# Attention over two layers: items written out, the transpose of the maxima moved, and the second layer's scores and values regrouped

**Profile.** The page is one execution under the profiler, slowest core; times in us unless marked ns, Lnnn a source line. Parts: engine busy times, 40 slices in busy tenths (PEclk is TensorE's granted clock), DMA queues, the critical chain, the costliest instruction groups (busy, mean ns, idle before and its releaser), DMA issues.

```text
span 847.6 us, 21867 instructions
## 1 busy us (share of the span) xinstructions
PE 798.0 (94%) x5952; PEld 420.1 (50%) x5952; DVE 616.8 (73%) x1569; ACT 534.1 (63%) x1099; POOL 310.5 (37%) x789
## 2 busy tenths in 40 slices
PE   5999999779999989999899999999999999999996
PEld 3666766424454544555354545454444444444342
DVE  5444444578888877888788888877777777787771
ACT  2444443336777766677567767777777777777774
POOL 1222222225446453554456464523233232323221
PEclk9999999969999998999999999999999999999999
DMA  8999999953243432334333431334232232332310
GB/s 243 319 316 295 301 314 340 324 173 97 73 124 99 130 107 80 105 105 122 101 112 98 139 98 51 98 89 106 69 86 83 70 85 70 85 85 70 85 30 26
DMA packets 94329, 114.46 MB, mean 135 GB/s; under 512 B 8348, under 2 KB 73884, under 8 KB 94236
## 3 DMA queue, kind: packets, MB, share of 16 engines
q1 hardware_dynamic: 94260, 113.72, 44.9%
HBM read 59.80 MB, written 49.96 MB: 130 GB/s over the span
## 4 chain that ended last, share of the span: by engine, by line
PE 68%; issue 17%; DMA 5%; SPq 3%; POOL 3%; DVE 2%; ACT 2%; POOLq 0%; DVEq 0%; ACTq 0%
PE pv_bank L758 19%; PE by_key L740 19%; PE by_query L707 15%; PE by_key L745 6%; DMA qs<-mrow 5%; POOL probs L482 3%; PE pv_bank L768 2%; PE misc L796 2%; SPq L351 1%; PE by_key L775 1%; DVE probs L1105 1%; PE misc L787 1%; PE misc L814 1%; PE misc L815 1%; ACT probs L936 1%
## 5 line engine op out<-in xcount | busy, mean ns | idle before, releaser
L936 ACT ACTIVATE probs<-by_key 128x512 f32<-128x512 f32 x440 | 252.5, 590 | 35.9 <-PE by_key L740 32.6
L740 PE MATMUL by_key<-qs,ks 120*128 120x256 bf16 x1280 | 241.2, 276 | 25.8 <-DMA qs<-mrow 13.9
L707 PE MATMUL by_query<-ks,qs 96*128 96x512 bf16 x640 | 215.1, 388 | 3.9 <-DVE mx L1076 3.7
L758 PE MATMUL pv_bank<-probs,vtile 128*32 128x256 f32 x2560 | 197.5, 392 | 2.8 <-ACT probs L936 1.2
L740 PEld LDWEIGHTS by_key<-qs,ks 120*128 120x128 bf16 x1280 | 98.5, 98 | 197.1 <-ACT probs L936 51.1
L936 ACT ACTIVATE probs<-probs 128x512 f32<-128x512 f32 x200 | 116.9, 622 | 90.7 <-DVE probs L1105 90.7
L1079 DVE TENSOR_REDUCE mx<-by_query 128x2 f32<-128x870 f32 x160 | 168.9, 1056 | 0.0
L1068 DVE TENSOR_REDUCE mx<-by_query 128x2 f32<-128x154 f32 x320 | 100.7, 315 | 65.4 <-PE by_query L707 62.8
L525 POOL TENSOR_TENSOR weighed<-weighed,mask_sb 128x64 f32<-128x64 f32 x80 | 23.4, 293 | 306.7 <-DVE weighed L1089 306.7
L758 PEld LDWEIGHTS pv_bank<-probs,vtile 128*32 128x32 f32 x2560 | 55.4, 108 | 89.0 <-issue 74.2
L1076 DVE CUSTOM_DVE_ANT_0 fused<-by_query,ctx_sb 128x435 bf16<-128x435 f32 x160 | 92.0, 605 | 0.0
(11 more groups left out here) (117 smaller groups left out, 941.1 us busy)
## 6 DMA issues: line engine op xcount, KB each, us to landing
ks<-k_stack SPq DMA_DIRECT2D x80, 288.0 KB
k_stack<-probs SPq DMA_DIRECT2D x48, 384.0 KB, 4.4
qs<-q_stack SPq DMA_DIRECT2D x80, 144.0 KB
sem_k_dram<-probs SPq DMA_DIRECT2D x16, 512.0 KB, 4.6
sem_k<-sem_k_dram SPq DMA_DIRECT2D x12, 512.0 KB, 4.9
k_stack<-probs SPq DMA_DIRECT2D x48, 96.0 KB, 3.5
q_stack<-probs SPq DMA_DIRECT2D x24, 192.0 KB, 2.3
q_stack<-q_parts SPq DMA_DIRECT2D x24, 192.0 KB, 2.8
```

The source lines that it names most:

```text
L707: mm = pe.matmul(by_query_bank[j % 2][:, t, :], qs[0:MROW, g, j, t * P:(t + 1) * P], ks[0:MROW, g, j, :], start=True, stop=True)
L740: mm = pe.matmul(o[:, c * S:(c + 1) * S], ks[0:KROWS, g, j, k * P:(k + 1) * P], qs[0:KROWS, g, j, :], start=(not here or c == 0), stop=not ...
L758: mm = pe.matmul(pv_bank[VW * j:VW * (j + 1), 0:S], vtile[:, g, c, j, :], probs[:, (HG * g + j) % RING, c * S:(c + 1) * S], start=(c == 0) ...
L936: act.activation(place, src, ACT.Exp, scale=SCALE).then_inc(probs_ready.sem, 1)
```

**Timings so far.**

| what | value |
|---|---|
| median of 3 runs | 847.88 us (846.98 to 849.23) |
| the profiled execution: time, span | 849.34 us, 847.6 us |
| busy TensorE / VectorE / ScalarE / GpSimd | 94% / 73% / 63% / 37% |
| chain that ended last | TensorE 68%, issue 17%, DMA 5% |
| TensorE `by_key` from 120 rows | 1280 matmuls, mean 276 ns |
| TensorE values, `pv_bank` | 2560 matmuls, mean 392 ns |
| ScalarE exponential of 128x512 from `by_key` | 440, mean 590 ns |
| VectorE maximum of 128x870 (second layer) | 160, mean 1056 ns |

**Reference program.**

```python
# layer 0
text_out = softmax(q_h @ k_h.T * scale) @ v_h
text_probs = softmax(q @ k_text.T * scale)
sem = (text_probs @ text) @ ip.T * scale
ip_probs = softmax(q_h @ ip_k_h.T * scale + 0.5 * sem) * spatial_mask
out = (text_out + ip_probs @ ip_v_h) @ Wout + bout + x
# layer 1, on that output as x
out = (softmax(q @ k.T * s) @ v + softmax(q @ k_ip.T * s) @ v_ip) @ Wo.T + bo + x
```

**Modification.** The loops over the items become straight code on every engine. `TURN` goes from 10 to 6 in the first layer, so the maxima are transposed behind score half four and not six, and ScalarE's copy moves with it. In the second layer `by_key` halves are issued two at a time, the value products in two bursts of 16 instead of four of 8, and for items 9 to 15 the maxima are transposed into `misc`, the bank of the output projection, with waits so that the two uses do not meet.

```diff
-TURN = (10, 6)
-BESIDE = ((0, 3, 3, 4, 8, 9, 12, 14), (0, 0, 5, 6, 9, 9, 13, 13))
+TURN = (6, 6)
+BY_KEY_AT = ((0, 2, 4, 6, 8, 10, 12, 14), (0, 0, 4, 4, 8, 8, 12, 12))
+BESIDE = ((0, 3, 3, 4, 8, 9, 12, 14), (1, 1, 5, 5, 9, 9, 13, 13))
-PE_PV = ((3, 7, 10, 11), (3, 4, 7, 9))
+PE_PV = ((3, 6, 7, 11), (2, 2, 10, 10))
-ACT_TAKE, ACT_COPY, ACT_HI = ((9, 4), (10, 8), 15)
-DVE_WEIGH, DVE_FINISH, DVE_REST = ((15, 10), 1, 15)
+ACT_TAKE, ACT_COPY, ACT_HI = ((6, 6), (10, 10), 15)
+DVE_WEIGH, DVE_FINISH, DVE_REST = ((15, 13), 1, 15)
...
-        turned_max = by_key_bank[0][:, 0:S // 2].bitcast(BF16)
...
-                for layer in range(LAYERS):
-                    n0 = layer * B
-                    item(n0, layer, 0)
-                    if layer == 0:
-                        with eng.Fori(0, (B - 2) // 2) as pair:
-                            item(pair * 2 + 1, layer, 1)
-                            item(pair * 2 + 2, layer, 0)
-                    else:
-                        with eng.Fori(n0 + 1, n0 + B - 1) as n:
-                            item(n, layer, 0)
-                    item(n0 + B - 1, layer, 1)
+                for n in range(ITEMS):
+                    item(n, n // B, n % 2)
...
+        def beside_scores(n):
+            return n > B
+
+        def turned_max(n):
+            bank = misc if beside_scores(n) else by_key_bank[0]
+            return bank[:, 0:S // 2].bitcast(BF16)
...
-                if i == TURN[layer] // 2 + 1 and turned:
+                if i == TURN[layer] // 2 + 1 and turned and not beside_scores(n):
                     pe.wait_ge(m_row_out.sem, m_row_out.at(n, g + 2))
...
-            def turn_max(n, g):
+            def turn_max(n, g, during):
                 pe.wait_ge(m_split.sem, m_split.at(n, 4 * (g + 1)))
                 pe.wait_ge(m_row_out.sem, m_row_out.at(n, g))
+                if beside_scores(during):
+                    pe.wait_ge(y_ready.sem, y_ready.at(during - 1, 1 if g == 3 else 0))
+                    pe.wait_ge(q1_rest.sem, q1_rest.at(B - 1, 1))
...
             def turn_o(n, layer):
                 pe.wait_ge(joined.sem, joined.at(n, 2 * NG))
+                if beside_scores(n + 1) and n < ITEMS - 1:
+                    pe.wait_ge(m_row_out.sem, m_row_out.at(n + 1, 3))
...
-                        if at % 2 == 0:
-                            by_key(n, layer, g, at // 2, slot, turned=not (final and g == NG - 1))
+                        for i in range(HALVES):
+                            if BY_KEY_AT[layer][i] == at:
+                                by_key(n, layer, g, i, slot, turned=not (final and g == NG - 1))
                         if at == TURN[layer] and not (final and g == NG - 1):
-                            bank_read(n, layer, g, at // 2 + 1)
+                            if not beside_scores(n):
+                                bank_read(n, layer, g, at // 2 + 1)
```

More of the change, by code:

```diff
@@ L769, in turn_values @@
                 mm.then_inc(values_ready.sem, 1)
-            def turn_max(n, g):
+            def turn_max(n, g, during):
                 pe.wait_ge(m_split.sem, m_split.at(n, 4 * (g + 1)))
                 pe.wait_ge(m_row_out.sem, m_row_out.at(n, g))
+                if beside_scores(during):
+                    pe.wait_ge(y_ready.sem, y_ready.at(during - 1, 1 if g == 3 else 0))
+                    pe.wait_ge(q1_rest.sem, q1_rest.at(B - 1, 1))
                 for t in range(QT):
-                    mm = pe.transpose(turned_max[:, t * P:(t + 1) * P], mpart_wide[:, t * MR:t * MR + P], id_b[:, :])
+                    mm = pe.transpose(turned_max(during)[:, t * P:(t + 1) * P], mpart_wide[:, t * MR:t * MR + P], id_b[:, :])
                 mm.then_inc(m_turned.sem, 1)
@@ L825, in _ @@
                 if i == 3:
-                    turn_max(0, 0)
+                    turn_max(0, 0, 0)
             def item(n, layer, slot):
@@ L835, in item @@
                     for at in range(STEPS):
-                        if at % 2 == 0:
-                            by_key(n, layer, g, at // 2, slot, turned=not (final and g == NG - 1))
+                        for i in range(HALVES):
+                            if BY_KEY_AT[layer][i] == at:
+                                by_key(n, layer, g, i, slot, turned=not (final and g == NG - 1))
                         if at == TURN[layer] and not (final and g == NG - 1):
-                            bank_read(n, layer, g, at // 2 + 1)
+                            if not beside_scores(n):
+                                bank_read(n, layer, g, at // 2 + 1)
                             if g < NG - 1:
-                                turn_max(n, g + 1)
+                                turn_max(n, g + 1, n)
                             else:
-                                turn_max(n + 1, 0)
+                                turn_max(n + 1, 0, n)
                         if at == PE_TURN_VALUES[layer] and before:
@@ L944, in copy_scores, with take_m_rows @@
                                ACT.Copy).then_inc(s_copied.sem, 1)
-            def take_m_rows(n, g):
+            def take_m_rows(n, g, during):
                 act.wait_ge(m_turned.sem, m_turned.at(n, g + 1))
                 act.wait_ge(m_row_in.sem, m_row_in.at(n, g))
-                act.activation(mrow[:, :], turned_max[0:MR, :], ACT.Copy).then_inc(m_row_out.sem, 1)
+                act.activation(mrow[:, :], turned_max(during)[0:MR, :], ACT.Copy).then_inc(m_row_out.sem, 1)
             def copy_pv(n, g):
@@ L961, in take_oT @@
                         .then_inc(oT_ready.sem, 1)
-            take_m_rows(0, 0)
+            take_m_rows(0, 0, 0)
             for s in (*unit_stored, sem_k32_stored, sem_k_stored):
@@ L979, in item @@
                         if at == ACT_TAKE[layer] and g < NG - 1:
-                            take_m_rows(n, g + 1)
+                            take_m_rows(n, g + 1, n)
                         elif at == ACT_TAKE[layer] and not (edge and n == ITEMS - 1):
-                            take_m_rows(n + 1, 0)
+                            take_m_rows(n + 1, 0, n)
                         if at == ACT_COPY[layer] and g > 0:
```

**Outcome.** New time over old: 0.9916, so faster.

The median is 841.85 us (840.83 to 842.15, 4 runs) against 848.56 us of before, measured beside it; the ratio is 0.9916 with a 95% interval of 0.9894 to 0.9937. The kernel is 6.7 us faster; 17 us were forecast. The time lies near the slow end of the stated range of 817 to 843 us.

A forecast was written before the change was run, and what follows sets the result against it. TensorE was taken to set the pace through both attention layers, except at the first layer's two back edges. Gains of 10 + 5 + 2 = 17 us gave a forecast of 831 us, with a range of 817 to 843.

The forecast's parts named there:

- back edges: First layer's loop: writing the items out saves 4 us of standstill and 1 us of slow clock per edge, about 10 us.
- earlier transpose: First layer: maxima's row leaves about 2 us earlier; half of TensorE's 9.6 us of transfer waits is counted, 5 us gained.
- The second layer: Second layer: bursts, pairs, the maxima's other bank and the output's turn together were counted as 2 us gained.
- fewer and longer bursts of value products: Second layer: merging bursts of 8 into 16 and saving two entries gains some 19 us over 40 groups.
- score halves issued in pairs: Second layer: pairs refill both score banks at once and wait on exponentials, returning about 0.5 us a group, 20 us.
- transposing the maxima into the bank of the output projection: Second layer: releasing the first score bank saves a few us; turning the output behind the row's copy costs about as much.

**Why the prediction was right in direction and wrong in size.**

The kernel became 6.7 us faster (848.56 to 841.85 us), where 17 us were forecast in three terms: 10 us from the loop's back edges (the jumps from a loop's end to its start), 5 us from the earlier transpose of the maxima in the first layer, 2 us from the second layer. The middle term failed, and its sign was wrong. Written-out items alone give 9.7 us. The second layer's new order gives about 2 us more. The first layer's new order takes back 5.0 us: with it alone put back, the kernel takes 836.8 us (834.3 to 837.6) and not 841.9 us (840.8 to 842.2). That is the main cause of the missing time.

**The back edges: right.** The forecast was 4 us of standstill and 1 us of slow clock for each of two edges; the sum held, the split into the two was not tested. The kernel before with its items written out, and nothing else, takes 838.62 us instead of 848.29 us, the median of before over that set of runs. In the trace of before the two items with an edge are 5.5 and 4.0 us longer than their neighbours. The 3.0 us of ScalarE that nothing in the profile explained, and the drop of TensorE's granted clock to 0.71, a mean over 10 us, are gone with the jump: written out, the same 10 us have a clock of 1.00. The Trainium skill says, on the page "Runtime: NRT & Kernel Launch", section "Instruction fetch mechanics", that a taken branch whose target is not in the engine's small window of instructions must fetch it before it goes on. The standstill at the jump of the two-item loop, 2.96 us of ScalarE at the first, fits that, but no run shows that fetching was what took the time. The trace shows no such gap at the second layer's loop of one item, whose items are 35.9 to 36.2 us long in the kernel before and 35.9 us written out; why the two loops differ stays open.

**The earlier transpose: wrong, and the main cause of the missing time.** The step that failed was to count half of TensorE's waits for the maxima's transfer (9.6 us in the first layer) as time to be gained because VectorE is close behind, and to put at nothing what the moved work costs where it now stands: the transpose itself, and a burst of 16 value products (TensorE's multiplication of the weights with the values) that went with it, which the forecast did not price. The waits were slack, and the move lengthened a stretch that TensorE paces.

A group of the first layer is a chain of two legs, and the engine that sets the pace changes between them. The marks are VectorE's adds to the scores (`probs<-by_key`): one for score half 2, and a double one for halves 6 and 7, of the halves 0 to 7. Here is a group with the first layer's order of before (written-out items, second layer as changed); each row has its start and duration, and in brackets the idle time and what ended it:

```profile
260.92 0.39 PE L739 MATMUL by_key<-qs,ks 120*128 120x256 bf16 x2
...
261.35 0.69 DVE L1112 TENSOR_TENSOR probs<-by_key,wv_sb 128x512 f32<-128x512 f32 x1 [0.35 <-PE by_key L739]
...
263.39 0.38 PE L739 MATMUL by_key<-qs,ks 120*128 120x256 bf16 x2
...
264.07 0.12 PEld L778 LDWEIGHTS by_key<-id_b,mpart 128*128 128x128 bf16 x2 [0.27 <-ACT probs L950]
264.08 0.29 PE L778 MATMUL by_key<-id_b,mpart 128*128 128x128 bf16 x2
...
265.30 0.39 PE L739 MATMUL by_key<-qs,ks 120*128 120x256 bf16 x2
...
265.73 1.29 DVE L1112 TENSOR_TENSOR probs<-by_key,wv_sb 128x512 f32<-128x512 f32 x2 [0.58 <-PE by_key L739]
...
267.05 0.39 PE L739 MATMUL by_key<-qs,ks 120*128 120x256 bf16 x2 [0.49 <-DVE probs L1112]
...
268.58 0.29 DVE L1096 TENSOR_TENSOR weighed<-pv_bank,inv 128x128 f32<-128x128 f32 x1
...
270.04 0.69 DVE L1112 TENSOR_TENSOR probs<-by_key,sem_k 128x512 f32<-128x512 f32 x1 [0.42 <-issue]
```

The same group of the whole change:

```profile
262.71 0.39 PE L739 MATMUL by_key<-qs,ks 120*128 120x256 bf16 x2
...
263.14 0.69 DVE L1112 TENSOR_TENSOR probs<-by_key,wv_sb 128x512 f32<-128x512 f32 x1 [0.35 <-PE by_key L739]
263.16 0.38 PE L739 MATMUL by_key<-qs,ks 120*128 120x256 bf16 x2
...
263.99 0.13 PEld L778 LDWEIGHTS by_key<-id_b,mpart 128*128 128x128 bf16 x2 [0.42 <-DVE probs L1112]
264.02 0.27 PE L778 MATMUL by_key<-id_b,mpart 128*128 128x128 bf16 x2
...
265.28 0.11 PEld L739 LDWEIGHTS by_key<-qs,ks 120*128 120x128 bf16 x2 [0.48 <-ACT mrow L956]
...
267.30 0.39 PE L739 MATMUL by_key<-qs,ks 120*128 120x256 bf16 x2
...
267.73 1.29 DVE L1112 TENSOR_TENSOR probs<-by_key,wv_sb 128x512 f32<-128x512 f32 x2 [0.20 <-PE by_key L739]
...
270.58 0.29 DVE L1096 TENSOR_TENSOR weighed<-pv_bank,inv 128x128 f32<-128x128 f32 x1
...
272.04 0.69 DVE L1112 TENSOR_TENSOR probs<-by_key,sem_k 128x512 f32<-128x512 f32 x1 [0.41 <-issue]
```

In the first leg, from the single add to the double one, VectorE ends up waiting for half 6, and half 6 comes where TensorE's fixed order puts it: this leg is TensorE's. In the second leg VectorE goes without a gap from the double add through maxima and reciprocals to the output's weighing (`weighed`), 268.58 - 265.73 = 2.85 us and 270.58 - 267.73 = 2.85 us, and TensorE has time to spare until its next value products, which by the program wait for `weighed` to have read their bank. Those 8 products and half 2 close the leg. Its pace up to the weighing is VectorE's. The wait for the transfer lay in the second leg, ahead of half 0. In the kernel before, one group had it, between a double add and the next single one:

```profile
266.93 1.29 DVE L1105 TENSOR_TENSOR probs<-by_key,wv_sb 128x512 f32<-128x512 f32 x2 [0.58 <-PE by_key L740]
...
268.13 0.31 DVE L1068 TENSOR_REDUCE mx<-by_query 128x2 f32<-128x154 f32 x1
...
268.43 0.39 PE L740 MATMUL by_key<-qs,ks 120*128 120x256 bf16 x2 [0.66 <-DMA qs<-mrow]
...
271.27 0.69 DVE L1105 TENSOR_TENSOR probs<-by_key,sem_k 128x512 f32<-128x512 f32 x1 [0.43 <-PE by_key L740]
```

That leg is 271.27 - 266.93 = 4.34 us; in the group of the whole change, without the wait, it is 272.04 - 267.73 = 4.31 us. The wait cost 0.03 us at most. The first leg grew, from 265.73 - 261.35 = 4.38 us to 267.73 - 263.14 = 4.59 us. The five pairs of legs of an item, in us from the same rows:

| kernel | first legs | second legs | item |
|---|---|---|---|
| first layer's order of before | 4.81, 4.38, 4.38, 4.31, 4.81 | 4.44, 5.08, 4.24, 4.31, 4.24 | 45.00 |
| whole change | 4.82, 4.60, 4.59, 4.60, 4.81 | 4.44, 5.07, 4.25, 4.31, 4.24 | 45.72 |
| transpose late, values early | 4.82, 4.37, 4.36, 4.30, 4.81 | 4.46, 5.07, 4.54, 4.50, 4.45 | 45.68 |
| transpose early, values late | 5.03 to 5.13 | 4.25 to 5.08 | 47.65 |

Between the first two rows the first legs grow by 0.7 us an item and the second legs not at all; the items grow by 0.7 us. Over the six items between the first layer's outputs that is 4.3 us, about what putting the order back gained (5.0 us by the medians). The two moves were also run one by one. With the values early and the transpose late the kernel took 840.8 us: the first legs are short again, but only 8 products and not 16 stand between the transpose and half 6. Half 0 follows the transpose by 2.97 us as in the old order, and so starts 1.76 us into the second leg instead of 267.05 - 265.73 = 1.32 us; that no longer fits, and three of the five second legs grow. With the transpose early and the values late it took 858.7 us: the first leg waits for ScalarE's copy.

What adds 0.21 us to the first leg is read from the trace and not isolated by a run. Most of it is the transpose's own wait. In the old order TensorE transposes 264.08 - 263.39 = 0.69 us after it begins half 5; in the new order 264.02 - 263.16 = 0.86 us after it begins half 3. In its new place the transpose must find the bank of half 2 read, which VectorE does only at the start of that leg, and the waits of its weight load in the first layer name VectorE's add (9.7 us, 25 times, or 0.39 us each); in the old order it waits for ScalarE's copy of half 4 (10.7 us, 39 times, or 0.27 us each). About 0.05 us more lies behind the burst of 16: the next score half starts 265.30 - 264.08 = 1.22 us after the transpose in the old order and 1.27 us in the new one, where its weight load at 265.28 waits for ScalarE's copy of the maxima.

A tempting row was wrong here as well. After the change VectorE waits 23.0 us for query scores in the first layer. Issuing these scores ahead of the burst removed the waits and made the kernel slower, 847.8 us: the work pushed half 6 back (first legs of 4.82 us), and VectorE waited for that. Its wait for query scores lay inside a leg that ends at half 6 in any case.

**The second layer: the sum came near by luck, its terms were not right.** The forecast set 19 us from fewer and longer bursts of value products against 20 us of waits from score halves issued in pairs, and a few us each way for transposing the maxima into the bank of the output projection instead of a score bank. Against written-out items alone, the second layer's new order gives 838.62 - 836.82 = 1.8 us by the medians, no more than the runs of either kernel spread; by the lengths of items and ends in the two profiled executions it is 3.3 us, of which 1.0 us is a shorter end that the whole change, with the same code there, does not have. The bursts have the length that was forecast, 1.00 us. The other bank was not a side matter: without it the kernel takes 851.3 us, 9.5 us more, because in four groups of an item's five paired halves then wait 0.47 us behind the transpose. The fifth group, with the output projection, is 8.53 us long with the other bank and 8.15 us without: that is the price of sharing it, and it gives back less than a quarter of what the others gain. With the pairs and bursts but without that bank an item takes 36.7 us, 0.8 us more than with the old order. The bursts and the pairs were not run apart, so how these two share the loss stays open.

**What to carry to other kernels.**

Before counting a wait as gain, find the two points in which the period closes and ask, in that stretch, which engine has no gap; a wait of the other engine there is slack as long as it fits, however often the profile lists it. An edit that moves work is priced by the stretch it moves into. When a change has several parts, time the simplest alone: here straight code alone was faster than the whole change, and the whole change with the first layer's order left as it was was the fastest, 836.8 against 838.6 us.

**What the runs showed of the hardware.**

In the kernel before, the jump back of a loop of two items cost 5.5 and 4.0 us, ScalarE standing still for 3.0 us of each. At the first, TensorE did nothing from 316 to 318 us, and its granted clock, 1.00 up to 318 us (2.4 GHz), was 0.50 from 320 to 324 us, the lower of its two levels (1.2 GHz), and 1.00 again from 326 us. A loop of one item, in the same kernel, showed no such gap. With the items written out, the instruction queues moved 0.72 and 0.34 MB against 0.34 and 0.39 MB before, with no visible cost: items took 45.00 us in the first layer against 45.09 us without an edge in the loop.
